# Order of the first expert products and place of the last weighings in a two-layer gated attention and expert kernel

## The edit

In `first_hidden`, which takes the place of `hidden(0)`, both blocks of a bank take their passes with the high rows before either takes the pass with the low rows. Expert 5's turned sum on TensorE stands between the halves of the last `expert_out`. On VectorE expert 3's weighing follows the split of expert 5, expert 4's that of expert 6, and expert 5's stands between the two halves of the last split. GpSimd's additions each wait for a given count of split halves.

```diff
+            def first_hidden():
+                pe.wait_ge(s["x3h_sb"], 1)
+                pe.wait_ge(s["w1h_sb"], 4)
+                pe.wait_ge(s["w1l_sb"], 4)
+                for p in range(2):
+                    for f in (2 * p, 2 * p + 1):
+                        dst, w = KS[p][:, (f % 2) * S:(f % 2) * S + S], slice(f * 128, (f + 1) * 128)
+                        pe.matmul(dst, w1h[:, w], x3h[:], start=f % 2 == 0, stop=False, skip_group_check=True)
+                        pe.matmul(dst, w1l[:, w], x3h[:], start=False, stop=False, skip_group_check=True)
+                    if p == 0:
+                        pe.wait_ge(s["x3l_sb"], 1)
+                    for f in (2 * p, 2 * p + 1):
+                        dst, w = KS[p][:, (f % 2) * S:(f % 2) * S + S], slice(f * 128, (f + 1) * 128)
+                        pe.matmul(dst, w1h[:, w], x3l[:], start=False, stop=True, skip_group_check=True).then_inc(s["h_ps"], 1)
...
+            def add_turned(e):
+                pe.wait_ge(s["te_sb"], e + 1)
+                for qt in range(2):
+                    pe.matmul(Z[qt], half(te[e % 5], qt), ident, start=e == E - 3, stop=False, skip_group_check=True)
...
                 for f in range(FB):
                     w = slice((FB * e + f) * 128, (FB * e + f + 1) * 128)
+                    if (e, f) == (E - 1, 2):
+                        add_turned(E - 3)
                     if f % 2 == 0:
                         pe.wait_ge(s["hl_sb"], 2 * e + f // 2 + 1)
...
-            hidden(0)
+            first_hidden()
...
-            for e in (E - 3, E - 2):
-                pe.wait_ge(s["te_sb"], e + 1)
-                for qt in range(2):
-                    pe.matmul(Z[qt], half(te[e % 5], qt), ident, start=e == E - 3, stop=False)
+            add_turned(E - 2)
...
-            def split(e):
-                for p in range(2):
+            def split(e, halves=range(2)):
+                for p in halves:
...
-            for e in range(2, E):
-                if e == E - 1:
+            for e in range(2, E - 1):
+                split(e)
+                if 3 <= e <= 5:
                     weigh_expert(e - 3)
-                split(e)
-                if 3 <= e < E - 1:
-                    weigh_expert(e - 3)
-            for e in range(E - 3, E):
-                weigh_expert(e)
+                if e >= 5:
+                    weigh_expert(e - 2)
+            split(E - 1, (0,))
+            weigh_expert(5)
+            split(E - 1, (1,))
+            weigh_expert(6)
+            weigh_expert(7)
...
             for e in range(E - 3):
-                if e == 3:
-                    pool.wait_ge(s["hl_sb"], 2 * E)
+                pool.wait_ge(s["hl_sb"], (10, 12, 12, 14, 16)[e])
                 pool.wait_ge(s["te_sb"], e + 1)
```

More of the change, by code:

```diff
@@ L457, in hidden @@
                     dst, w = KS[2 * (e % 2) + f // 2][:, (f % 2) * S:(f % 2) * S + S], slice((FB * e + f) * 128, (FB * e + f + 1) * 128)
[L458 to L461, removed]
                     pe.matmul(dst, w1h[:, w], x3h[:], start=True, stop=False)
                     pe.matmul(dst, w1l[:, w], x3h[:], start=False, stop=False)
-                    if e * FB + f == 0:
-                        pe.wait_ge(s["x3l_sb"], 1)
                     pe.matmul(dst, w1h[:, w], x3l[:], start=False, stop=True).then_inc(s["h_ps"], 1)
+            def add_turned(e):
+                pe.wait_ge(s["te_sb"], e + 1)
+                for qt in range(2):
+                    pe.matmul(Z[qt], half(te[e % 5], qt), ident, start=e == E - 3, stop=False, skip_group_check=True)
             def expert_out(e):
@@ L663, in _ @@
                 expert_out(e)
-            for e in (E - 3, E - 2):
-                pe.wait_ge(s["te_sb"], e + 1)
-                for qt in range(2):
-                    pe.matmul(Z[qt], half(te[e % 5], qt), ident, start=e == E - 3, stop=False)
+            add_turned(E - 2)
             pe.wait_ge(s["acc_sb"], E - 3)
             for qt in range(2):
-                pe.matmul(Z[qt], half(acc, qt), ident, start=False, stop=False)
+                pe.matmul(Z[qt], half(acc, qt), ident, start=False, stop=False, skip_group_check=True)
             for qt in range(2):
                 pe.wait_ge(s["te_sb"], E + qt)
-                pe.matmul(Z[qt], half(te[(E - 1) % 5], qt), ident, start=False, stop=True).then_inc(s["zT_ps"], 1)
+                pe.matmul(Z[qt], half(te[(E - 1) % 5], qt), ident, start=False, stop=True, skip_group_check=True).then_inc(s["zT_ps"], 1)
         @block.scalar
```

## The computation

```python
logits = jnp.einsum('bsd,ed->bse', tgt, Wr) + br
top_v, top_i = jax.lax.top_k(logits, 2)
top_w = jax.nn.softmax(top_v, axis=-1)
router_w = jnp.sum(one_hot(top_i, n_exp) * top_w[..., None], axis=-2)
h = jax.nn.relu(jnp.einsum('bsd,efd->bsef', tgt, W1) + b1)
o = jnp.einsum('bsef,edf->bsed', h, W2) + b2
tgt2 = jnp.einsum('bsed,bse->bsd', o, router_w)
return _layer_norm(tgt + tgt2, gamma, beta)
...
x = x + jnp.tanh(g_ffn[1]) * _L1_ffn_ref(_layernorm(x, axis=-1), ...)
```

## Baseline

| | before |
|---|---|
| device time, median of 3 runs | 98.28 us (98.22 to 98.42) |
| profiled execution, its own time | 98.55 us |
| its span on the slowest core | 96.8 us |
| TensorE products busy | 87.9 us, 91% |
| VectorE busy | 63.5 us, 66% |
| ScalarE busy | 57.3 us, 59% |
| GpSimd busy | 45.0 us, 46% |

### Its profile

How to read it: one execution, slowest core, us unless ns; L and a number is a source line. 1 busy time by engine, 2 the same in 40 slices (tenths; PEclk the granted TensorE clock), 3 DMA queues, 4 the chain that set the end, 5 groups by cost and what they waited for, 6 DMA issues and landing times. The chain is left out here.

```text
span 96.8 us, 2384 instructions; the slowest of 8 cores (95.5 to 96.8 us)
## 1 busy us (share of the span) xinstructions
PE 87.9 (91%) x926; PEld 78.0 (81%) x926; DVE 63.5 (66%) x176; ACT 57.3 (59%) x133; POOL 45.0 (46%) x71
## 2 busy tenths in 40 slices
PE   5998999999999788999999998989999999999910
PEld 5985988888979666887879885869999999998910
DVE  5824348899469946339987504643899788798570
ACT  3333375796443949357899462228986998886000
POOL 4799899894100432069999990140000033300620
PEclk9999999999999999999999999999999999999995
DMA  1899999998100000000000000000000000000001
GB/s 23 197 212 302 290 314 328 326 332 308 54 0 10 3 0 0 0 0 0 0 7 0 7 0 0 0 0 0 7 0 0 0 0 0 7 3 0 0 0 54
DMA packets 2671, 6.74 MB, mean 70 GB/s; under 512 B 719, under 2 KB 1616, under 8 KB 2276
## 3 DMA queue, kind: packets, MB, share of 16 engines
q1 hardware_dynamic: 2308, 6.32, 21.9%
q10 hardware_dynamic: 288, 0.19, 0.8%
q0 software_dynamic: 64, 0.08, 0.3%
HBM read 6.46 MB, written 0.13 MB: 68 GB/s over the span
## 5 line engine op out<-in xcount | busy, mean ns | idle before, releaser
L272 PE MATMUL BK<-zeros 128*128 128x256 f32 x102 | 19.3, 327 | 2.4 <-DVE zeros L1001 1.2
L865 DVE TENSOR_REDUCE mxs<-BK 128x2 fp32r<-128x512 f32 (+1 forms) x28 | 17.6, 684 | 5.2 <-PE BK L332 2.9
L272 PEld LDWEIGHTS BK<-zeros 128*128 128x128 f32 x102 | 15.7, 220 | 3.1 <-DVE zeros L1001 1.2
L708 ACT ACTIVATE P<-BK 128x512 f32<-128x512 f32 (+1 forms) x28 | 14.2, 579 | 3.4 <-PE BK L378 3.3
L729 ACT ACTIVATE P<-BK,late 128x256 f32<-128x256 f32 x32 | 12.5, 478 | 1.7 <-PE BK L466 1.7
L988 DVE TENSOR_TENSOR stacks_sb<-P,stacks_sb 128x512 fp32r<-128x512 f32 x16 | 10.9, 691 | 1.6 <-ACT stacks_sb L735 1.2
L1111 POOL TENSOR_TENSOR w1l<-w1raw,w1h 128x1024 fp32r<-128x1024 f32 x4 | 9.4, 2374 | 3.4 <-DVE lo_q L851 3.4
L357 PE MATMUL BK<-stacks_sb 32*128 32x128 f32 (+1 forms) x112 | 9.5, 282 | 0.1
L482 PE MATMUL BK<-stacks_sb,w2h 128*128 128x256 f32 x32 | 9.5, 297 | 0.1
L1111 POOL TENSOR_TENSOR w2l<-w2raw,w2h 128x1024 fp32r<-128x1024 f32 x4 | 9.4, 2387 | 0.0
L462 PE MATMUL BK<-hi_k,w1h 128*128 128x256 f32 x32 | 9.2, 287 | 0.1
(11 more groups left out here) (221 smaller groups left out, 203.7 us busy)
## 6 DMA issues: line engine op xcount, KB each, us to landing
w1raw<-in_w SPq DMA_DIRECT2D x2, 1024.0 KB, 11.3
w2raw<-in_w SPq DMA_DIRECT2D x1, 2048.0 KB, 18.4
late<-in_late SPq DMA_DIRECT2D x1, 472.0 KB, 7.1
wkv<-in_kv SPq DMA_DIRECT2D x1, 320.0 KB, 9.6
wqo<-in_qo SPq DMA_DIRECT2D x1, 320.0 KB, 10.3
wkv<-in_kv SPq DMA_DIRECT2D x1, 256.0 KB, 5.5
wqo<-in_qo SPq DMA_DIRECT2D x1, 256.0 KB, 6.5
cin<-in_ctx ACTq DMA_DIRECT2D x1, 128.0 KB, 3.3
```

Source lines behind the costliest of these rows:

```text
L272: pe.matmul(dst, zeros[:, 0:128], zeros[:], start=start, stop=True, skip_group_check=True)
L708: act.activation(P[:, at:at + len(ts) * w], bank(kbank(2 * n + j), 0, len(ts) * w), ACT.Exp, scale=SCALE).then_inc(s["exp_sb"], 1)
L865: dve.tensor_reduce(mxs[l][:, q, at:at + len(ts)], BK[:, QBANKS[l][n][j]].rearrange("p (h k) -> p h k", k=keys), AX, ALU.max).then_inc(s[" ...
```

## Expected

The prediction took TensorE to set the pace where the change acts, with two short stalls left. 98.28 - 0.22 (start) - 0.25 (end) = 97.81 us, with 0.04 given back 97.85 us; range 97.62 to 98.15 us.

## Measured

Change in run time: -0.77%.

| | before | after |
|---|---|---|
| device time, median | 98.25 us (98.10 to 98.42, 4 runs) | 97.54 us (97.47 to 97.61, 4 runs) |
| profiled execution, its own time | 98.55 us | 97.54 us |
| its span on the slowest core | 96.8 us | 95.7 us |
| TensorE products busy | 87.9 us, 91% | 86.9 us, 91% |
| VectorE, ScalarE, GpSimd busy | 63.5, 57.3, 45.0 us | 62.8, 57.2, 45.1 us |

The ratio is 0.9923, with a 95% interval of 0.9905 to 0.9941: 0.71 us faster by the medians. The forecast was 97.85 us, within 97.62 to 98.15. The direction was right, and the gain was larger than the range allowed.

A forecast was written before the change was run, and what follows sets the result against it.

The forecast's parts named there:

- The start: First expert's products on TensorE: two high-row products fill the wait for the low rows, taking back 0.22 us.
- The end: Last expert's output: expert 5's four passes move into TensorE's idle time there, net gain 0.25 us.
- Four passes taken off the end: Expert 5's four passes leave the sums behind the last output, which shrink by 0.5 us.
- The output was to end 0.2 to 0.3 us later: Last expert's output on TensorE, with expert 5's four passes placed in its idle time, ends 0.2 to 0.3 us later.
- The accumulator: Its last addition on GpSimd finishes earlier, starting one addition later in its list and not two; no size given.
- The weighing between the halves of the last split: Expert 5's weighing, 0.44 us, falls into VectorE's 0.37 us idle time, costing at most 0.1 us, covered by moved sums.
- The rival: GpSimd's additions beside VectorE's splits and a long weighing delay the last output 0.5 us or more: 98.55 us; slower, chance 0.08.
- The 0.04 us given back for shifted waits: Allowance over the whole kernel for waits that shift: 0.04 us added to the summed 97.81 us, giving 97.85.

## Afterwards

### Why the prediction was wrong in size and right in direction

The kernel was forecast at 97.85 us, in a range of 97.62 to 98.15, and measured at 97.54 against 98.25. In one sentence, the main cause: TensorE, the engine that sets the pace, saves time at two places, 0.23 us where it waited for the low part of the rows before its first expert products, and 0.39 us around the last expert's output and the sums behind it. From the start of VectorE's subtraction that makes this low part to the start of the last norm's statistics, the mean over eight cores fell from 27.40 to 26.75 us. The distances below run from start to start and are such means, except where single times are given.

- **The start: two independent products fill the wait for the low rows, 0.22 us, and the gain lives to the end. Right.** VectorE's first split starts 1.97 us behind that subtraction, not 2.20. With this new order of the products alone the kernel took 98.18 us beside 98.39, ratio 0.9971, and the distances behind it were those of before. The gain survives because the activations, splits and router weights hang on these products and move with them, and TensorE is full in between.

- **The end: expert 5's turned sum moves into TensorE's idle time within the last output, net 0.25 us. The step that failed.** The term measured 0.39 us (last subtraction of the last split to the statistics, 3.41 to 3.02). Its three parts:
  - Four passes taken off the end were priced at 0.5 us; they are 0.44 us. The row of eight has 1.05 us because it runs to the end of the last pass; start to start the eight take 0.89 us (90.34 to 91.23), 0.11 us a pass.
  - The output was to end 0.2 to 0.3 us later; it ends 0.15 us later (last subtraction to last weighing, 1.76 to 1.91 us). The passes run in TensorE's idle time, and the gap between the two halves of the output grew only from 0.31 to 0.48 us on the slowest cores.
  - The accumulator was said to finish earlier and priced at nothing. It had cost 0.09 us: GpSimd's two last additions ended at 91.16 us and TensorE loaded it at 91.21, so that four passes took 0.53 us. With the turned sum put back, but the accumulator early, last weighing to statistics is 1.56 us, where it was 1.65 before the change.

  0.44 + 0.09 - 0.15 = 0.38 us, and 0.39 is measured.

- **The accumulator is more than a term of 0.09 us: it is the second condition.** With the additions of experts 3 and 4 both behind the last split, and all else as changed, the kernel took 98.17 us, ratio 0.9969 where the whole change has 0.9923. Last weighing to statistics grew from 1.11 to 1.52 us, and the end brought nothing (3.42 us from last subtraction to statistics, 3.41 before). On the slowest cores GpSimd is through 2.39 us behind the start of the last subtraction when both additions stand behind the split, as it was before the change (2.38), while TensorE with the sum moved loads the accumulator at 2.05. So taking passes off TensorE's end pays here only if GpSimd, which is 46% busy over the span, delivers some 0.4 us earlier too. The forecast named the move and did not see that it rested on it.

- **The weighing between the halves of the last split costs at most 0.1 us. Right, and it cost nothing**: from the start of that split to its last subtraction it is 1.53 us before and after, since the weighing (0.45 us to the next start) takes the place of VectorE's idle 0.37 us.

- **The rival, GpSimd's additions slowing VectorE's splits until the last output starts late, did not come.** They do slow single instructions of the splits (below), but the experts in between stayed at 20.24 us from first to last split (20.27 before). Nothing slowed the last split: on the slowest core the fourth addition ends 0.05 us into it (86.66 us against 86.61), and the fifth starts at 88.91, behind it.

- **The 0.04 us given back for shifted waits were not lost**: no distance behind the first split grew, but for the 0.15 us at the output.

With 0.23 and 0.39 us instead of 0.22 and 0.25, and nothing given back, the sum would have been 98.28 - 0.62 = 97.66 us, inside the range. The other 0.1 us to 97.54 is not traced to an instruction and its cause stays open. The interval of the ratio, 0.58 to 0.93 us of gain, holds the 0.65 us of the distances. Two measured scatters are as large as the rest: the kernel before had a median of 98.25 us in four runs and of 98.39 in 31 later ones, and VectorE's subtraction of the low part, ahead of which nothing was changed, starts at 64.21 us in the profiled execution before and at 64.05 after (means of eight cores; 64.31, 64.32 and 64.07 with three other kernels).

### What to carry to other kernels

When work is taken off the end of one engine's list, look at every other input of the instruction that is left there: here the 0.44 us of passes taken off TensorE's end were worth nothing without GpSimd's earlier accumulator. The sign of it in the kernel before was that TensorE loaded the accumulator 0.05 us after GpSimd's last addition ended. Price a pipelined pass by the distance between starts, and a group put into an idle gap by what sticks out of the gap. A three-pass product has two passes that need only the high part, and here issuing those of two blocks first hid the making of the low part, and no distance behind it grew.

### What else the runs showed of the hardware

A conversion or subtraction of a split on VectorE takes longer when it starts beside an addition of GpSimd. Before the change the conversion of a split ran beside an addition and took 0.78 us, where 0.43 is usual (VectorE and GpSimd, timeline):

```profile
77.83 0.74 POOL L1227 TENSOR_TENSOR w1raw<-ctxT,w1raw 128x256 f32<-128x256 f32 x1 [13.12 <-DVE w1raw L997]
...
78.07 0.78 DVE L984 CAST stacks_sb<-P 128x512 fp32r<-128x512 f32 x1 [0.32 <-ACT P L729]
```

After it that conversion takes 0.43 us again, but one subtraction, beside the third addition (83.84 to 84.65 us), takes 1.11 where 0.69 is usual:

```profile
83.62 0.43 DVE L1001 CAST stacks_sb<-P 128x512 fp32r<-128x512 f32 x1
...
83.84 0.81 POOL L1247 TENSOR_TENSOR w1raw<-w1raw 128x256 f32<-128x256 f32 x1 [0.17 <-POOL w1raw L1247]
...
84.08 1.11 DVE L1005 TENSOR_TENSOR stacks_sb<-P,stacks_sb 128x512 fp32r<-128x512 f32 x1
```

The same holds wherever the two meet: in the profiled executions of all six kernels there are 80 places where VectorE's instruction starts over 0.06 us ahead of the addition's end, and in each VectorE's instruction grows by 0.14 or 0.15 us less than the stretch for which the two overlap (0.35 us for 0.50 in the first pair above, 0.42 for 0.57 in the second).

The Trainium skill, "SBUF — State Buffer", section "Who interferes with whom", says that an instruction of VectorE with two SBUF inputs, or one in a mode that uses both of its ports, shares a port with an instruction of GpSimd that reads SBUF, and that the one that issues second blocks until the other is through. The trace agrees in which of the two is delayed, and the delay ends 0.14 or 0.15 us before the end that the profile gives for the addition. The subtraction has two SBUF inputs; that the conversion, with one, runs in such a mode is not shown, but it is delayed in the same way. Neither place was on the path that sets the end.

The distance from one expert to the next was not the same on all cores: 2.98 to 2.99 us on some and 3.06 on others for the last ones, in every profiled execution, both before and after and at a granted clock of 1.00 in the stretches read (cores 0, 1 and 4). Four cores had 3.06 before and three after, of which two were the same. It is in TensorE's own pace: from 76 to 86 us of the kernel before, products start 0.118 us apart on core 1 and 0.114 us apart on core 0. That moves a core by some 0.2 us without any change of the kernel; what causes it was not tried.
